# A vision tower kernel: the base positions of the second choice are picked by POOL, those of the first by DVE

## The chip, the cores and the metric

The kernel runs on one core of one Trainium2 chip. The metric is device time in microseconds, the median of the runs. The engines are PE (TensorE), DVE (VectorE), ACT (ScalarE), POOL (GpSimd) and SP (SyncE, which only issues DMAs).

## The reference

Four images of 64x64 pixels and 64 channels pass through a tokenizer, an attention layer and a mixture of experts. Cut to what matters here:

```
h = linear(depthwise_conv3x3(batchnorm(x)))          # 4096 tokens per image, 64 wide
h = concat(cls_token, h)
h = h + attention_with_decay_mask(layernorm(h))
xf = layernorm(h)
logits = xf @ Wr + br                                # 64 experts
topk_logits, topk_idx = top_k(logits, 2)
gates = softmax(topk_logits)
out = sum over experts e of combine[:, e] * (relu(xf @ W1[e] + b1[e]) @ W2[e] + b2[e])
h = h + out
```

## The kernel before

The work has two stages. The **first stage** (up to about 330 us) goes over the tokens in GROUPS = 16 groups; a group has TILES = 8 tiles of 128 tokens (four tiles of each of two images). Per group it does the convolution, the attention step with a running state, the second norm, the router's logits, the choice of two experts for each token, and the position of each token in a list per expert. Each token's row is then written to its position in `slot_rows` in DRAM. The **second stage** reads these lists unit by unit, runs the experts' two matmuls on them, first for all first choices (pass a, results scattered to `second_rows`), then for all second choices (pass b, results scattered to `out`).

The first stage is a software pipeline that is written out by hand. `pipeline(*stages)` steps i from -1 to GROUPS + MAX_LAG - 1, and in each step an engine's stages run in the listed order, each for group i - lag. Every engine runs its own instruction stream strictly in order; the streams are tied together by semaphores. On DVE the order in one step is:

```
(2, sums2), (2, center2), (3, tops), (3, gaps), (3, indices), (2, roots2), (3, indices_float),
(2, scaled2), (3, one_hots), (3, earlier_tiles), (0, sums1), (0, center1),
(1, masked(0)), (3, ranked), (1, masked(1)), (3, counted), (1, states(0, 2)),
(1, states(2, STEPS)), (0, roots1), (0, scaled1), (0, cls_rest), (3, picked), (3, slots_summed),
(1, residual), (3, slots_out)
```

The steps that find the positions of group g are these:
- `one_hots` (L1232) writes `hot`, bf16, [128, tile, choice, expert]: for each token a 1 at each of its two experts.
- PE's `ranks` (L693, L697) multiplies `hot` by a triangle and by ones; `ranked` (L1041) adds the running counts `cnt` and writes `base_of`, [128, 2 x 64]; `counted` (L1045) moves `cnt` on. `ranked` raises s_pos to 5g + 1. PE's `products` (L727) waits for it, as it needs the bank that `ranked` has read.
- `picked` (L1092) multiplies `hot` by `base_of`, broadcast over the 8 tiles, into `pick`: 1024 elements per partition. `slots_summed` (L1097) sums `pick` over the experts into `posf`, two positions per token.
- `slots_out` (L1104, L1105) adds the rank within the group, and writes the slot numbers `posi` and a column of the row.
- POOL scatters the eight tiles of rows by eight indirect DMAs (L582). It waits for s_rows and for s_pos at 5(g + 1), the end of `slots_out`.

On POOL, ahead of the scatters of group 10, stand a wait for the first images' convolutions and three memsets (L573, L575, L576) of the rows that pad the lists; ahead of those of group 15 stands `pad_ends` (L566), which waits for DVE's `padding` and scatters the pad rows. `residual` (L1240) adds the attention's output to h after PE's `project` (L759), and starts the second norm of that group.

After the last group DVE computes tables (L1065 to L1348); they go to DRAM and back into one partition by DMAs on ACT's queue (L1586, L1588). SP's loads of the second stage (L508, L516), ACT's copies of weights (L1635) and PE's work wait for the tables; SP and PE also wait until all scatters of the first stage have landed. PE fills some waits with `keep_busy` (L804), matmuls whose results nobody reads.

Of the kernel before, what the change touches and what calls it, by code (L numbers as in the profile page):

```python
# [21 lines left out]
ALU = mybir.AluOpType  # L22
# [19 lines left out]
E, HID = 64, 128  # L42
K2 = 2
# [93 lines left out]
def tower(nc, x, cls_rows, consts, bn, conv_w, conv_b, lin_w, lin_b, wqkv, bqkv_col, bqkv_row,  # L137
          wr, br_row, experts, b2_row, out):
    with ExitStack() as ctx:
        def sb(name, shape, dt=F32):  # L140
            return ctx.enter_context(nc.sbuf_tensor(name, shape, dt))
# [4 lines left out]
        def sem(name):  # L146
            return ctx.enter_context(nc.semaphore(name))
# [60 lines left out]
        hot = sb("hot", [P, TILES, K2, E], BF16)  # L208
        pick = sb("pick", [P, TILES, K2, E])
        same = sb("same", [P, K2, TILES, TILES])  # L210
        prior = sb("prior", [P, K2, TILES])
        base_of = sb("base_of", [P, K2 * E])
# [55 lines left out]
        def all_tiles(ap, n=E):  # L268

            return ap.unsqueeze(1).to_broadcast([P, TILES, n])  # L270
# [52 lines left out]
        s_topi = sem("s_topi")  # L323
        s_hot = sem("s_hot")
        s_prior = sem("s_prior")
        s_tail = sem("s_tail")
        s_rank = sem("s_rank")
        s_count = sem("s_count")
        s_move = sem("s_move")
        s_pos = sem("s_pos")  # L330
# [38 lines left out]
        POS, LN, SQ, TAIL, ROWS = 5, 4, TILES + 1, 2, 3  # L369
# [34 lines left out]
        def home(g):  # L404
            return g % HOMES
# [46 lines left out]
        def cls_after(eng, *names):  # L452
            eng.wait_ge(cls_step, max(CLS.index(n) for n in names) + 1)
# [101 lines left out]
        @block.gpsimd  # L555
        def _(pool):
            cls_after(pool, "posi")
            nc.gpsimd.indirect_dma_start(slots, bass.IndirectOffsetOnAxis(cposi[0:B, 0:1], 0),
                                         crow[0:B, :], None).then_inc(cls_sent, 16)

            def pad_ends():

                pool.wait_ge(s_tbl, PADS)
                pool.wait_ge(pads_set, 3)

                nc.gpsimd.indirect_dma_start(  # L566
                    slots, bass.IndirectOffsetOnAxis(pad_at[0:EXT, 0:1], 0),
                    pad_rows.rearrange("p n c -> p (n c)"), None).then_inc(padded, 16)

            for g in range(GROUPS):  # L570
                if g == GPP + 2:
                    pool.wait_ge(s_conv, 2 * GPP)
                    pool.memset(pad_rows, 0.0).then_inc(pads_set, 1)  # L573
                    pool.wait_ge(pads_set, 1)
                    pool.memset(pad_rows[:, :, DEST:DEST + 1], FAR).then_inc(pads_set, 1)  # L575
                    pool.memset(pad_rows[:, :, RANK1:RANK1 + 1], FAR).then_inc(pads_set, 1)  # L576
                if g == GROUPS - 1:
                    pad_ends()
                pool.wait_ge(s_rows, ROWS * (g + 1))
                pool.wait_ge(s_pos, POS * (g + 1))  # L580
                for t in range(TILES):
                    nc.gpsimd.indirect_dma_start(  # L582
                        slots, bass.IndirectOffsetOnAxis(posi[home(g)][:, t:t + 1], 0),
                        rows[home(g)][:, t, :], None).then_inc(s_sent[home(g)], 16)
            last_slot = pool.alloc_register("last_slot")
            pool.reg_mov(last_slot, SLOTS1 - 1)
            last_out = pool.alloc_register("last_out")
            pool.reg_mov(last_out, OUT_ROWS - 1)

            def send_a(n, r):  # L590
                wanted = pool.snap(units_ready)
                pool.wait_ge(a_y, wanted)
                pool.reg_add(units_ready, units_ready, 1)
                for k in range(UB):
                    nc.gpsimd.indirect_dma_start(  # L595
                        slots1, bass.IndirectOffsetOnAxis(ydst[r][:, k:k + 1], 0), xin[r][:, k, :], None,
                        bounds_check=last_slot, oob_is_err=False).then_inc(a_sent[r], 16)

            def send_b(n, r):
                wanted = pool.snap(units_ready)  # L600
                pool.wait_ge(b_y, wanted)
                pool.reg_add(units_ready, units_ready, 1)
                for k in range(UB):
                    nc.gpsimd.indirect_dma_start(  # L604
                        out_rows, bass.IndirectOffsetOnAxis(ydst[r][:, k:k + 1], 0), xin[r][:, k, ACC:ROW1], None,
                        bounds_check=last_out, oob_is_err=False).then_inc(b_sent[r], 16)
            units_ready = pool.alloc_register("units_ready")
            for send in (send_a, send_b):
                pool.reg_mov(units_ready, 1)
                with pool.Fori(0, LAPS) as n:  # L610
                    for r in range(RING):
                        send(n, r)
# [265 lines left out]
        def _(v):  # L878
# [210 lines left out]

            def picked(g):  # L1090
                v.wait_ge(s_pos, POS * g + 1)
                v.tensor_tensor(pick[:].rearrange("p t k e -> p t (k e)"), hot[:].rearrange("p t k e -> p t (k e)"),  # L1092
                                all_tiles(base_of[:], K2 * E), ALU.mult).then_inc(s_pos, 1)

            def slots_summed(g):
                v.wait_ge(s_pos, POS * g + 2)
                v.tensor_reduce(posf[:], pick[:], AX.X, ALU.add).then_inc(s_pos, 1)  # L1097

            def slots_out(g):
# [144 lines left out]
            def move_on():  # L1244

                def m(n):
# [19 lines left out]
# [3 lines that stand above are left out]
                     (1, residual), (3, slots_out))  # L1269

# [431 lines left out]
```

## Time and profile before

| what | us |
|---|---|
| median of 3 runs | 775.64 |
| lowest, highest run | 773.54, 776.57 |
| the profiled execution | 774.62 |
| its span | 772.5 |
| PE busy | 653.4 |
| DVE busy | 560.1 |
| ACT busy | 465.5 |
| POOL busy | 463.5 |

The span is the time from the first to the last instruction in the profile; the execution's own time is a little longer. Busy times are sums over the span; they do not tell in which stage an engine is late. PE's busy time holds the `keep_busy` matmuls.

### The profile page before, as it was taken

What the parts mean: (1) busy time and instruction counts of PE and PEld (TensorE: products, weight loads), DVE (VectorE), ACT (ScalarE), POOL (GpSimd) and SP (SyncE); (2) the same over time, 40 slices, a digit from 0 to 9 for tenths busy, and PEclk for the clock granted to TensorE, in tenths of its full rate; (3) what the DMA queues carried; (4) which work ended last, traced back from release to release, by engine and by line L of the source; (5) the groups of instructions that cost most, each with busy time, mean ns of one, the idle gap of its engine ahead of it and who ended that gap; (6) DMA issues with size and microseconds to landing.
All of it is one profiled execution on the core that took longest, in us unless ns stands there. A gap on an engine that the chain in (4) does not pass through costs nothing.

```text
span 772.5 us, 18362 instructions
## 1 busy us (share of the span) xinstructions
PE 653.4 (85%) x4964; PEld 443.3 (57%) x4964; DVE 560.1 (73%) x2430; ACT 465.5 (60%) x1591; POOL 463.5 (60%) x457
## 2 busy tenths in 40 slices
PE   2598889999999873779999799989999999999920
PEld 1244556556655553357676566666577777777710
DVE  5246899999999988747677568887198998497520
ACT  3568766766676643069999567776266666365300
POOL 0000354566558555727777777777277777777775
PEclk9899999999999986799999888999999999597665
DMA  8312299991000260323433233320422322232200
GB/s 283 95 29 57 69 227 162 176 154 36 21 18 21 93 276 18 89 55 86 99 83 79 73 76 76 79 52 21 116 57 75 83 81 74 70 79 80 68 16 0
DMA packets 85343, 65.66 MB, mean 85 GB/s; under 512 B 34888, under 2 KB 76643, under 8 KB 84947
## 3 DMA queue, kind: packets, MB, share of 16 engines
q1 hardware_dynamic: 69826, 45.77, 28.1%
q0 software_dynamic: 14464, 18.94, 8.6%
q8 instruction: 31, 0.51, 0.3%
q14 instruction: 44, 0.36, 0.2%
q10 hardware_dynamic: 978, 0.08, 0.1%
HBM read 30.33 MB, written 33.24 MB: 82 GB/s over the span
## 4 chain that ended last, share of the span: by engine, by line
PE 45%; ACT 16%; POOL 12%; issue 9%; DVE 9%; DMA 4%; ACTq 3%; SPq 1%; POOLq 0%; DVEq 0%
PE ps_conv L670 10%; POOL out L604 10%; PE ps_turn L804 8%; PE ps_q L840 6%; PE ps_k L840 5%; ACT img L1607 3%; ACT img L1597 3%; PE ps_v L759 2%; PE ps_o L749 2%; PE ps_o L742 2%; PE ps_q L705 2%; DMA img<-img 2%; PE ps_q L776 2%; ACT work L1635 1%; DVE ssum L1128 1%
## 5 line engine op out<-in xcount | busy, mean ns | idle before, releaser
L582 POOL DMA_INDIRECT slot_rows<-rows,posi x128 | 144.1, 1125 | 135.8 <-DVE rows L1105 99.2
L604 POOL DMA_INDIRECT out<-img,ydst x160 | 156.6, 979 | 63.2 <-issue 46.6
L595 POOL DMA_INDIRECT second_rows<-img,ydst x160 | 156.4, 978 | 61.4 <-issue 45.4
L1416 DVE SCALAR_TENSOR_TENSOR img<-b2s,img 64x64 f32<-64x64 f32 (+1 forms) x544 | 148.2, 283 | 42.2 <-ACT img L1597 31.9
L804 PE MATMUL ps_turn<-kc 128*128 128x512 f32 x306 | 172.8, 666 | 6.1 <-DVE rows L1105 3.5
L1635 ACT COPY work<-wall 128x192 f32 x216 | 58.6, 348 | 56.9 <-issue 48.5
L1516 ACT ACTIVATE norms<-norms 128x64 f32<-128x64 f32 x256 | 61.6, 242 | 17.4 <-DVE norms L1140 17.3
L804 PEld LDWEIGHTS ps_turn<-kc 128*128 128x128 f32 x306 | 52.7, 205 | 25.1 <-issue 20.4
L1597 ACT ACTIVATE img<-img 128x64 f32<-128x64 f32 x160 | 56.8, 426 | 0.0
L1423 DVE SCALAR_TENSOR_TENSOR img<-ps_v,img 128x64 f32<-128x64 f32 x160 | 34.3, 277 | 23.8 <-PE ps_v L854 22.9
L670 PE MATMUL ps_conv<-img,wtap 128*64 128x512 f32 x192 | 46.8, 640 | 4.0 <-DMA img<-img 4.0
L1516 ACT ACTIVATION_READ_ACCUMULATOR norms<-norms 128x1 f32 x256 | 48.0, 187 | 0.0
L1362 DVE SCALAR_TENSOR_TENSOR img<-kc,img,dense 128x64 f32<-128x64 f32 x160 | 36.1, 279 | 14.0 <-DMA img<-slot_rows 13.8
L1423 DVE SCALAR_TENSOR_TENSOR img<-ps_p,img 128x64 f32<-128x64 f32 x160 | 34.4, 277 | 13.8 <-PE ps_p L854 13.2
L670 PE MATMUL ps_conv<-wall,wtap 128*64 128x512 f32 x192 | 43.0, 596 | 0.0
L1607 ACT COPY img<-ps_conv 65x512 f32<-65x512 f32 x40 | 23.1, 578 | 32.2 <-PE ps_conv L822 32.2
L840 PEld LDWEIGHTS ps_q<-img,work 65*128 65x128 f32 x272 | 36.1, 211 | 11.2 <-ACT img L1607 9.8
L840 PEld LDWEIGHTS ps_q<-img,norms 65*128 65x128 f32 x272 | 34.7, 204 | 11.6 <-ACT img L1607 10.9
L840 PE MATMUL ps_q<-img,work 65*128 65x64 f32 (+1 forms) x272 | 38.3, 298 | 3.5 <-ACT img L1607 2.7
L840 PEld LDWEIGHTS ps_k<-img,work 65*128 65x128 f32 x272 | 34.1, 201 | 11.0 <-ACT img L1607 9.6
L840 PE MATMUL ps_q<-img,norms 65*128 65x64 f32 (+1 forms) x272 | 37.3, 292 | 3.5 <-ACT img L1607 2.7
L822 PEld LDWEIGHTS ps_conv<-kc,img 128*65 128x65 f32 x160 | 20.8, 147 | 33.1 <-issue 21.9
(255 smaller groups left out, 1353.9 us busy)
## 6 DMA issues: line engine op xcount, KB each, us to landing
second_rows<-empty SPq DMA_DIRECT2D x1, 10800.0 KB, 86.2
img<-second_rows SPq DMA_DIRECT2D x40, 270.0 KB, 3.0
wall<-experts SPq DMA_DIRECT2D x1, 6144.0 KB, 19.4
img<-slot_rows SPq DMA_DIRECT2D x96, 35.5 KB
second_rows<-img,ydst POOLq DMA_INDIRECT x160, 2.4
out<-img,ydst POOLq DMA_INDIRECT x160
img<-slot_rows SPq DMA_DIRECT2D x128, 17.8 KB
work<-x SPq DMA_DIRECT2D x4, 512.0 KB, 6.6
```

The lines of the kernel that those rows point to most:

```text
L582: nc.gpsimd.indirect_dma_start(slots, bass.IndirectOffsetOnAxis(posi[home(g)][:, t:t + 1], 0), rows[home(g)][:, t, :], None).then_inc(s_se ...
L595: nc.gpsimd.indirect_dma_start(slots1, bass.IndirectOffsetOnAxis(ydst[r][:, k:k + 1], 0), xin[r][:, k, :], None, bounds_check=last_slot, o ...
L604: nc.gpsimd.indirect_dma_start(out_rows, bass.IndirectOffsetOnAxis(ydst[r][:, k:k + 1], 0), xin[r][:, k, ACC:ROW1], None, bounds_check=las ...
L670: m = pe.matmul(ps_conv[b * C:(b + 1) * C, :], wtap[:, j, b, :], pass_view(g, j, b), start=j == 0, stop=j == PASSES - 1, skip_group_check= ...
L804: pe.matmul(ps_turn[:, :], ident, kc[:, 0:W], start=True, stop=True)
L840: m = pe.matmul(bank[:, k * span:(k + 1) * span], wst[r % 4][0:ONE + 1, k, 0:HID], xT[r % 2][0:ONE + 1, k * span:(k + 1) * span], start=Tr ...
L1416: m = v.scalar_tensor_tensor(acc, b2s[half, bass.ds(e, C)], weight(block_)[half], acc, ALU.mult, ALU.add)
L1423: m = v.scalar_tensor_tensor(acc, (ps_v, ps_p)[r % 2][:, k * C:(k + 1) * C], weight(k), acc, ALU.mult, ALU.add)
L1516: act.activation(sq_[:, t, :], xc_[:, t, :], ACT.Square, accum_out=sums[:, 1, t:t + 1]).then_inc(s_sq, 1)
L1597: m = act.activation(xin[r][:, k, ACC:ROW1], xin[r][:, k, 0:C], ACT.Identity, scale=xin[r][:, k, STD:STD + 1], bias=xin[r][:, k, MEAN:MEAN ...
L1607: act.copy(xT[r % 2][0:ONE + 1, :], (ps_conv, ps_tok)[r % 2][0:ONE + 1, :]).then_inc(copied, 1)
L1635: m = act.copy(wst[r % 4][:, k + first, :], wall[:, bass.ds(e, WCOLS)])
```

## The change

`picked` is split by choice. DVE does choice 0, 512 elements per partition. POOL does choice 1, 512 elements, in a new function `picked_second(g)` that is called at the head of each group's part of POOL's stream: behind the scatters of group g - 1 (and behind the memsets at g = 10), ahead of `pad_ends` (at g = 15) and of the scatters of group g. It waits for `ranked(g)`. `slots_summed(g)` waits for both halves, the second by a new semaphore `s_second`.

```diff
+        s_second = sem("s_second")
...
+            def picked_second(g):
+                pool.wait_ge(s_pos, POS * g + 1)
+                pool.tensor_tensor(pick[:, :, 1, :], hot[:, :, 1, :], all_tiles(base_of[:, E:K2 * E]), ALU.mult
+                                   ).then_inc(s_second, 1)
+
             for g in range(GROUPS):
                 if g == GPP + 2:
                     pool.wait_ge(s_conv, 2 * GPP)
...
+                picked_second(g)
                 if g == GROUPS - 1:
                     pad_ends()
                 pool.wait_ge(s_rows, ROWS * (g + 1))
...
             def picked(g):
                 v.wait_ge(s_pos, POS * g + 1)
-                v.tensor_tensor(pick[:].rearrange("p t k e -> p t (k e)"), hot[:].rearrange("p t k e -> p t (k e)"),
-                                all_tiles(base_of[:], K2 * E), ALU.mult).then_inc(s_pos, 1)
+                v.tensor_tensor(pick[:, :, 0, :], hot[:, :, 0, :], all_tiles(base_of[:, 0:E]), ALU.mult
+                                ).then_inc(s_pos, 1)

             def slots_summed(g):
                 v.wait_ge(s_pos, POS * g + 2)
+                v.wait_ge(s_second, g + 1)
                 v.tensor_reduce(posf[:], pick[:], AX.X, ALU.add).then_inc(s_pos, 1)
```

## Rows read from the trace of the kernel before

**Rows 1.** Page, part 1: busy us (share of the span) xinstructions of each engine.
```profile
PE 653.4 (85%) x4964; PEld 443.3 (57%) x4964; DVE 560.1 (73%) x2430; ACT 465.5 (60%) x1591; POOL 463.5 (60%) x457
```

**Rows 2.** Chain of waits, one round, 228 to 244 us: start us, us, what.
```profile
228.24 5.30 PE ps_conv L670 x24
...
237.67 0.29 DVE base_of L1041
...
243.77 5.30 PE ps_conv L670 x24
```

**Rows 3.** Timeline of DVE: start us, us, instruction [idle before <-releaser].
```profile
135.10 0.17 DVE L1105 TENSOR_TENSOR rows<-posf,prior 128x8 f32<-128x8 f32 x1
...
142.59 0.69 DVE L1128 TENSOR_REDUCE ssum<-h 128x8 f32<-128x512 f32 x1 [0.34 <-ACT h L1570]
...
146.90 0.69 DVE L1154 TENSOR_TENSOR norms<-norms,ssum 128x512 f32<-128x512 f32 x1
147.51 1.22 DVE L1092 TENSOR_TENSOR pick<-hot,base_of 128x1024 f32<-128x1024 bf16 x1
148.76 1.22 DVE L1097 TENSOR_REDUCE posf<-pick 128x16 f32<-128x1024 f32 x1
...
150.63 0.17 DVE L1105 TENSOR_TENSOR rows<-posf,prior 128x8 f32<-128x8 f32 x1
```

**Rows 4.** Timeline of POOL, first and last of the eight scatters of group 3.
```profile
136.05 1.36 POOL L582 DMA_INDIRECT slot_rows<-rows,posi  x1 [4.21 <-DVE rows L1105]
...
146.40 0.96 POOL L582 DMA_INDIRECT slot_rows<-rows,posi  x1 [0.30 <-issue]
```

**Rows 5.** Timeline of POOL: last scatter of group 9, and the memsets.
```profile
239.55 0.96 POOL L582 DMA_INDIRECT slot_rows<-rows,posi  x1 [0.30 <-issue]
240.51 3.90 POOL L573 MEMSET img<- 65x4544 f32 x1
244.47 0.21 POOL L575 MEMSET img<- 65x64 f32 x1
244.55 0.25 POOL L576 MEMSET img<- 65x64 f32 x1
```

**Rows 6.** Timeline of DVE: slots_summed of group 10.
```profile
241.91 1.22 DVE L1097 TENSOR_REDUCE posf<-pick 128x16 f32<-128x1024 f32 x1
```

**Rows 7.** Timeline of PE: turn_hn2 behind a long wait.
```profile
281.39 1.11 PE L768 MATMUL ps_turn<-kc,norms 128*128 128x128 f32 x4 [3.37 <-DVE norms L1154]
```

**Rows 8.** Windows: stretch, its length, busy us of each engine, PEclk, DMA, GB/s.
```profile
281.40:286.50 5.10, 4.94 (x36) 4.12 (x36) 2.67 (x6) 0.69 (x1) 4.18 (x4) 0.51 0.37 133
```

**Rows 9.** Timeline of POOL: last scatter of group 13, first two of group 14.
```profile
303.59 0.96 POOL L582 DMA_INDIRECT slot_rows<-rows,posi  x1 [0.30 <-issue]
304.85 0.96 POOL L582 DMA_INDIRECT slot_rows<-rows,posi  x1 [0.30 <-issue]
307.60 1.42 POOL L582 DMA_INDIRECT slot_rows<-rows,posi  x1 [1.79 <-issue]
```

**Rows 10.** Timeline of DVE: groups 14 and 15.
```profile
302.42 1.22 DVE L1097 TENSOR_REDUCE posf<-pick 128x16 f32<-128x1024 f32 x1
...
311.94 1.22 DVE L1097 TENSOR_REDUCE posf<-pick 128x16 f32<-128x1024 f32 x1
...
313.28 0.16 DVE L1105 TENSOR_TENSOR rows<-posf,prior 128x8 f32<-128x8 f32 x1
...
315.20 0.21 DVE L1088 TENSOR_SCALAR pad_at<-pad_f,kc 128x1 uint32<-128x1 f32 x1
```

**Rows 11.** Chain of waits, end of the first stage.
```profile
316.92 0.94 POOL slot_rows L566
...
327.70 2.31 DMA slot_rows<-rows,posi
...
330.15 1.05 SPq L508
```

**Rows 12.** Timeline of ACT: the first weights copied.
```profile
330.93 1.11 ACT L1635 COPY work<-wall 128x192 f32 x4 [25.85 <-issue]
```

## The prediction

> **What bounds the kernel now.** I read the busy times first [rows 1]: no engine is full over the whole span, so the answer must come from the stage the edit touches, the sixteen groups that end near 330 us. There I read the chain of waits for one round [rows 2]. One round is 15.53 us (taps at 228.24, next taps at 243.77). The chain of that round is PE and ACT but for one piece on DVE, from sums1 (L1128) to ranked (L1041, 237.67), which PE's products wait for. Neither picked (L1092) nor slots_summed (L1097) is on it. The DVE timeline says why [rows 3]: DVE is nearly full, but it waits 0.34 us for h2 ahead of L1128 in each round, so its work between ranked and the next sums1 has 0.34 us to spare and no more. Then POOL. Its 463.5 us [rows 1] of 772.5 look like room, but what counts is when it is free, so I read its timeline beside DVE's: the eight scatters of a group run from 136.05 to 147.36 (146.40 + 0.96) [rows 4], and DVE begins picked of the next group at 147.51 [rows 3]. POOL is thus freed 0.15 us before the work that it is to be given.
>
> **What is removed.** picked falls from 128x1024 (1.22 us) to 512 elements per partition. The nearest row for that is the 128x512 tensor_tensor L1154, 0.69 us, the next instruction 0.61 us behind it [rows 3]. DVE saves about 0.57 us in each of 16 groups, 9.1 us in all if every one were on the path. In steady rounds neither it nor what follows it up to sums1 is on the chain: the saving would only lengthen the wait of 0.34 us at L1128 [rows 2, 3]. What hides it is PE's and ACT's work on the next h2. I cost this saving at nothing; if PE's cover were gone it would be worth up to 9.1 us.
>
> **What POOL gets: x.** No POOL tensor_tensor is in the trace. The nearest POOL row is the memset: 4544 elements per partition in 3.90 us, 0.858 ns each [rows 5]. One stream of 512 elements at that rate is 0.44 us: the lower bound. Two inputs and an output, one after another, are three streams, 1.32 us; with 0.2 us of fixed cost (the 64-element memset, 0.21 us in all) the upper bound is 1.5 us. I take x = 1.2 us, nearer the upper end, since the form has three streams.
> The Trainium skill, GPSIMD Engine Reference, section Performance versus the Vector engine, gives 4497 ns for a tensor_tensor of 2048 fp32 elements; a quarter of it is an estimate of 1.12 us, and the sum would be 0.2 us lower by it.
>
> **The steady rounds.** The new instruction stands in POOL's queue behind the eight scatters of the group before, and slots_summed now waits for it. That closes a loop through both engines: slots_out (L1105 ends 135.27) to the first scatter at 136.05, 0.78 us; the scatters, 11.31; x; a semaphore step, 0.06 (as between the memsets, 244.41 to 244.47); then from slots_summed's start to the end of L1105, 148.76 to 150.80, 2.04. Sum 14.19 + x [rows 3 to 5]. The round takes 15.53, so the loop sets the round only where x is over 1.33 us. At 1.2 slots_summed starts at 147.36 + 1.2 + 0.06 = 148.62, not later than today's 148.76: cost nothing. At x = 1.5 it costs 0.17 us a round, some 2 us over 11 rounds.
> One more cost is possible, since both halves want to run in the same 1.2 us. If they run one after the other, slots_summed starts at 148.15 + 1.2 + 0.06 = 149.41, 0.65 us late; 0.34 of it goes into the wait at L1128, and 0.31 us a round is left, 3.1 us over ten rounds. Bounds 0 and 3.1; no row decides, and I take the middle, 1.5.
> The Trainium skill, SBUF — State Buffer, section Who interferes with whom, has it that a VectorE instruction with two SBUF inputs and a GpSimd instruction that reads SBUF exclude each other. By that rule the sum would have 3.1 here, without it 0; no row of the kernel before has such a pair.
>
> **Group 10.** There POOL's queue has the memsets of the pad rows (L573 to L576) ahead of picked_second(10). They run from 240.51 to 244.80 [rows 5]. Today they are covered: nobody waits for POOL then. After the edit picked_second(10) ends at 244.80 + x and slots_summed(10) starts at 244.86 + x = 246.06, against 241.91 [rows 6]: 4.15 us late. What is queued behind it on DVE is residual, the second norm, tops, indices and one_hots, for which PE waits, and sums1, with its 0.34 us of slack. 4.15 - 0.34 = 3.8 us. PE would be idle for part of that ahead of turn_hn2 (L768). The one such wait that the trace has, 3.37 us ahead of 281.39, was followed by a granted clock of 0.51, the 1.2 of the two levels, from 281.4 to 286.5 [rows 7, 8]. If that happens here, up to 5.1 x 0.49 = 2.5 us of PE's work is lost, part of it under waits; I leave it for the range.
>
> **The tail.** From group 13 on rounds have no new image work, and DVE gets ahead of POOL. The last scatter of group 13 ends at 303.59 + 0.96 = 304.55 and those of 14 follow at once at 304.85 [rows 9]; POOL has a backlog, which today costs little, as DVE does not wait for it. DVE starts slots_summed(14) at 302.42 and slots_summed(15) at 311.94 [rows 10]. After the edit both wait for POOL:
> - picked_second(14) runs 304.55 to 305.75; slots_summed(14) starts at 305.81 instead of 302.42, L1105 ends 1.51 later (311.94 to 313.44 is 1.50), at 307.32;
> - the scatters of 14 start 0.78 later, 308.10, and take 11.31: 319.41;
> - picked_second(15) ends at 320.61, slots_summed(15) starts at 320.67 instead of 311.94.
> Late by 8.7 us, or 6.3 + 2x. DVE's sums and POOL's scatters of one group and the next, which overlapped, now run one after another.
> What hangs on L1105 of group 15 (end 313.44): padding and the tables on DVE, then the table's two DMAs on ACT's queue, after which ACT copies its first weights at 330.93 [rows 12]; and PE's keep_busy. On POOL, the pad scatter waits for pad_at (315.20 + 0.21, so 2.0 after 313.44); from its start at 316.92 to the landing of the last scatter at 330.01 is 13.1 us. The second stage starts when both have arrived: SP's load at 330.15 [rows 10, 11]. The table is not later than 330.1, but cannot be much earlier, since ACT's own load of it stands ahead of 330.93 and SP's took 1.05 us: some 16.4 us after 313.44, and the POOL path would arrive 2.0 + 0.4 + 13.1 = 15.5 after it. So the table decides and 8.7 us pass through whole, less a few tenths: 8.5. I see nothing past 330 us that would take the delay back.
>
> **The sum.** 0 (steady) + 1.5 (both halves exclude each other in part) + 3.8 (group 10) + 8.5 (tail) = 13.8 us. The profiled execution took 774.62 us, its span is 772.5 (2.1 us lie around it); 774.6 + 13.8 = 788.4. The median of the runs, 775.64, is 1.0 above the profiled one, well within what runs differ by (773.54 to 776.57); 0.5% (3.9 us) is about what a measurement of this kernel can tell from no change.
>
> **Rivals.**
> - *POOL is much slower than its memset suggests*, x of 2 us or more (bf16 input, strided output). For: its scatters and memset say nothing on two inputs. Against: the three-stream bound of 1.5. The loop then sets each round: 14.19 + x - 15.53 is 0.66 us at x = 2, 7.3 over 11 rounds, and 8.9 + 3x = 14.9 instead of 12.5 for the rest: 774.6 + 22.2 = 797; at x = 3 it is 811. Chance 0.17.
> - *The delays are partly given back*: group 10's wait is swallowed as the rounds after it close up, or the tail's by POOL's scatters going faster when spread. For: group 14's own scatters hold a gap of 1.79 us today [rows 9] that may vanish (already not in my 11.31). Against: no round has slack but 0.34. About half of the sum stays: 774.6 + 6.9 = 781.5. Chance 0.1.
> - *Not slower.* The place is the head of POOL's queue: if picked_second did not have to sit out the scatters ahead of it, for instance if a POOL scatter is only issued and the tensor work runs beside it, DVE would find the second half done. Then DVE gains its 0.57 us in the groups whose picked is on the path, 12, 14 and 15: 1.7 us, 773. It decides if POOL can start before 302.4 in group 14. Against it: the memset starts at 240.51, the very moment at which the scatter in front (239.55 + 0.96) ends [rows 5]. Chance 0.05.
> - *My forecast*, POOL's queue order costs a few us at group 10 and most in the last two groups: 0.68.
>
> **Range and chances.** Forecast alone: low end x = 0.44, no exclusion, 8.9 + 1.3 = 10.2, so 785; high end x = 1.5 with 2.0 for the loop, 3.1, 2.5 for the clock and 1.5 if group 14's gap stays, 13.4 + 9.1 = 22.5, so 797. To keep 8 in 10 I take 783 to 798, which leaves outside the slow rival beyond x = 2, the middle one and the last. Slower by over 0.5% is the forecast, the first two rivals: 0.94; within 0.5%: 0.04; faster: 0.02.
>
> **What would show it.** POOL has 16 tensor_tensor rows, 128x512, of 1.1 to 1.3 us each; DVE's L1092 group falls to about 0.68. slots_summed is released by POOL in groups 10, 14 and 15, for about 3.5, 3 and 5 us or more; in steady rounds by a few tenths at most. The steady round stays within 15.5 to 15.9 us. The gap between the last two L1105 goes from 9.5 to about 15 us, and SP's first load moves from 330 to about 344. From there to the end all takes what it took. I am wrong if x is far from 1.2 (all terms move by it, steady ones most), if DVE never waits for POOL at 302, or if the later stages change their length.

## The result, and the profile after

The changed kernel takes 799.88 us (median of 4 runs, 796.99 to 802.88) against 775.45 for the kernel before: ratio 1.0311, 95% interval 1.0282 to 1.0341. Here and below, ratios are taken from those runs of a kernel that lie within 1.5% of its fastest run. It is slower, as forecast, but by 24.4 us where 13.8 were forecast, and 1.9 us above the range. The profiled execution took 801.21 us with a span of 799.1, 26.6 longer than the one of before.

The page of the changed kernel, span and busy times, answers to [rows 1]:

```profile
span 799.1 us, 18396 instructions
PE 649.5 (81%) x4964; PEld 440.9 (55%) x4964; DVE 568.2 (71%) x2430; ACT 467.2 (58%) x1591; POOL 486.3 (61%) x473
```

DVE gave away 16 x 0.54 us, 8.6, and yet is 8.1 us busier. As its work has become less, single instructions of it must have become longer. The timelines of DVE and POOL in one round of the changed kernel show where; they answer to [rows 3] and [rows 4]:

```profile
148.47 2.20 DVE L1162 TENSOR_TENSOR norms<-norms,ssum 128x512 f32<-128x512 f32 x1
150.60 0.68 DVE L1099 TENSOR_TENSOR pick<-hot,base_of 128x512 f32<-128x512 bf16 x1
151.31 1.22 DVE L1105 TENSOR_REDUCE posf<-pick 128x16 f32<-128x1024 f32 x1
...
153.18 0.17 DVE L1113 TENSOR_TENSOR rows<-posf,prior 128x8 f32<-128x8 f32 x1
```

```profile
147.96 0.96 POOL L589 DMA_INDIRECT slot_rows<-rows,posi  x1 [0.30 <-issue]
148.94 1.17 POOL L573 TENSOR_TENSOR pick<-hot,base_of 128x512 f32<-128x512 bf16 x1
154.13 1.42 POOL L589 DMA_INDIRECT slot_rows<-rows,posi  x1 [4.01 <-DVE rows L1113]
```

scaled1 (L1162, L1154 before) takes 2.20 us where it took 0.69. It ends 0.56 us after POOL's tensor_tensor does (150.67 against 150.11), and picked follows it. The chain of waits, which left DVE at ranked before [rows 2], now goes through scaled1 to PE's turn_hn:

```profile
148.47 2.21 DVE norms L1162
150.68 0.04 issue
150.73 0.66 PE ps_turn L691 x4
...
153.17 3.15 PE ps_conv L677 x13
```

Where the two executions part is read from the end of slots_out (start + length of L1105 before, L1113 after), group by group:

```
stretch                          before   after   difference (us)
slots_out of group 0 (at)         86.65   86.02     -0.6
group 1 to 9, eight steps, each   15.53   16.54     +7.4 in all (the first 16.67, one 15.68)
group 9 to 10                     15.52   19.58     +4.1
group 10 to 11                    17.07   19.63     +2.6
group 11 to 13                    31.52   32.74     +1.2
group 13 to 14                    11.39   14.87     +3.5
group 14 to 15                     9.51   15.54     +6.0
slots_out(15) to SP's first load  17.97   16.68     -1.3
first load to the end            441.1   444.85     +3.8
sum                                                +26.6 (+26.7 by rounded lines)
```

The three waits that the prediction named are there. These are the rows of DVE's slots_summed of groups 10, 14 and 15; they answer to [rows 6] and [rows 10]:

```profile
252.76 1.22 DVE L1105 TENSOR_REDUCE posf<-pick 128x16 f32<-128x1024 f32 x1 [4.61 <-POOL pick L573]
...
320.52 1.22 DVE L1105 TENSOR_REDUCE posf<-pick 128x16 f32<-128x1024 f32 x1 [4.04 <-POOL pick L573]
...
336.06 1.22 DVE L1105 TENSOR_REDUCE posf<-pick 128x16 f32<-128x1024 f32 x1 [6.58 <-POOL pick L573]
```

Group 10 waits behind the memsets as forecast, the timeline of POOL (compare [rows 5]):

```profile
247.33 3.91 POOL L579 MEMSET img<- 65x4544 f32 x1
251.29 0.21 POOL L581 MEMSET img<- 65x64 f32 x1
251.38 0.26 POOL L582 MEMSET img<- 65x64 f32 x1
251.50 1.16 POOL L573 TENSOR_TENSOR pick<-hot,base_of 128x512 f32<-128x512 bf16 x1
```

The second stage starts at a lower granted clock. First the windows of the changed kernel from SP's first load on, then those of the kernel before for the same stretches:

```profile
354.30:364.30 10.00, 6.80 (x26) 4.69 (x24) 3.24 (x24) 5.34 (x18) 0.00 (x0) 0.72 0.23 45
364.30:374.30 10.00, 10.00 (x51) 7.71 (x51) 6.12 (x39) 7.36 (x23) 5.87 (x6) 0.77 0.37 83
374.30:384.30 10.00, 10.00 (x60) 7.08 (x59) 6.98 (x44) 9.71 (x32) 7.56 (x9) 1.00 0.37 86
```

```profile
331.40:341.40 10.00, 7.42 (x38) 4.58 (x37) 4.24 (x30) 6.41 (x22) 0.00 (x0) 0.86 0.25 45
341.40:351.40 10.00, 10.00 (x63) 7.35 (x62) 7.23 (x47) 9.53 (x31) 7.65 (x8) 1.00 0.43 95
```

### The profile page after: what moved, and what is told of

Its sections match the earlier page's. It is cut to its first block, busy times and chain, and to the rows that moved or that the text cites. A ratio compares the mean times of both kernels' runs of the same rounds, so it can differ in the third digit from the quotient of the medians.

```text
span 799.1 us, 18396 instructions
## 1 busy us (share of the span) xinstructions
PE 649.5 (81%) x4964; PEld 440.9 (55%) x4964; DVE 568.2 (71%) x2430; ACT 467.2 (58%) x1591; POOL 486.3 (61%) x473
## 4 chain that ended last, share of the span: by engine, by line
PE 34%; POOL 20%; ACT 15%; issue 12%; DVE 10%; DMA 4%; ACTq 3%; SPq 1%; DVEq 0%; POOLq 0%
POOL out L611 14%; PE ps_conv L677 8%; PE ps_turn L811 6%; POOL slot_rows L589 4%; PE ps_q L847 4%; PE ps_k L847 3%; ACT img L1605 3%; ACT img L1615 3%; DVE norms L1162 3%; PE ps_v L766 2%; ACT img L1624 2%; PE ps_q L712 1%; DMA img<-img 1%; ACTq L1638 1%; PE ps_q L783 1%
## 5 line engine op out<-in xcount | busy, mean ns | idle before, releaser
L589 POOL DMA_INDIRECT slot_rows<-rows,posi x128 | 144.7, 1131 | 98.6 <-DVE rows L1113 62.6
L602 POOL DMA_INDIRECT second_rows<-img,ydst x160 | 158.2, 989 | 63.8 <-issue 45.4
L611 POOL DMA_INDIRECT out<-img,ydst x160 | 158.3, 989 | 61.0 <-issue 46.0
L811 PE MATMUL ps_turn<-kc 128*128 128x512 f32 x306 | 170.8, 659 | 10.6 <-DVE rows L1113 9.5
L1431 DVE SCALAR_TENSOR_TENSOR img<-ps_p,img 128x64 f32<-128x64 f32 x160 | 34.3, 277 | 17.1 <-PE ps_p L861 16.6
L573 POOL TENSOR_TENSOR pick<-hot,base_of 128x512 f32<-128x512 bf16 x16 | 18.7, 1168 | 38.8 <-DVE base_of L1048 38.5
L847 PEld LDWEIGHTS ps_k<-img 65*128 65x128 f32 x272 | 33.4, 198 | 12.4 <-ACT img L1615 11.9
```

Of the source, the lines that this page charges most:

```text
L602: nc.gpsimd.indirect_dma_start(slots1, bass.IndirectOffsetOnAxis(ydst[r][:, k:k + 1], 0), xin[r][:, k, :], None, bounds_check=last_slot, o ...
L611: nc.gpsimd.indirect_dma_start(out_rows, bass.IndirectOffsetOnAxis(ydst[r][:, k:k + 1], 0), xin[r][:, k, ACC:ROW1], None, bounds_check=las ...
L811: pe.matmul(ps_turn[:, :], ident, kc[:, 0:W], start=True, stop=True)
L847: m = pe.matmul(bank[:, k * span:(k + 1) * span], wst[r % 4][0:ONE + 1, k, 0:HID], xT[r % 2][0:ONE + 1, k * span:(k + 1) * span], start=Tr ...
L1431: m = v.scalar_tensor_tensor(acc, (ps_v, ps_p)[r % 2][:, k * C:(k + 1) * C], weight(k), acc, ALU.mult, ALU.add)
```

## Experiments

Theory A: a POOL tensor_tensor and a DVE instruction with two SBUF inputs exclude each other, and in steady rounds this holds scaled1. Theory B: the rounds are longer only because slots_summed waits for POOL's queue. The kernel before, run again beside each group of experiments, took 774 to 787 us, more scattered than at first; in about half the profiled executions, of kernels of all kinds, one or two of the steps between groups 5 and 7 take 2 to 5 us more (see the end). So ratios are against the runs of the kernel before made beside each run, and the theories are told apart by single steps in the traces.

**POOL's half after DVE's.** In picked_second:

```diff
-                pool.wait_ge(s_pos, POS * g + 1)
+                pool.wait_ge(s_pos, POS * g + 2)
```

> POOL's half waits for DVE's half (s_pos 5g + 2) instead of for ranked alone. Theory A (a POOL tensor_tensor and a DVE instruction with two SBUF inputs exclude each other, and it is scaled1 and picked that are held in steady rounds, which closes a loop of 16.54 us): scaled1 is no longer held (0.69 us in every round), the round falls from 16.54 to about 15.9 us, and the whole is 5 to 9 us below the changed kernel, 791 to 795. Theory B (no exclusion; the rounds are longer only because slots_summed waits for POOL's queue): POOL's half starts later than now, so nothing is gained, 800 to 808. Groups 10, 14 and 15 stay as late as they are by both.

Measured: 797.21 us, ratio 1.0252 (1.0203 to 1.0301). scaled1 is 0.69 us in every round, and the steps of groups 2 to 9 are 15.88 us. The timeline of DVE:

```profile
148.23 0.69 DVE L1162 TENSOR_TENSOR norms<-norms,ssum 128x512 f32<-128x512 f32 x1
148.84 0.69 DVE L1099 TENSOR_TENSOR pick<-hot,base_of 128x512 f32<-128x512 bf16 x1
150.88 1.22 DVE L1105 TENSOR_REDUCE posf<-pick 128x16 f32<-128x1024 f32 x1 [1.35 <-POOL pick L573]
```

A later start of POOL's half shortens the round by 0.66 us; theory B cannot have that. The wait moves from inside scaled1 to slots_summed, where only 15.88 - 15.53 = 0.35 us of it count. As a whole the run is above the 791 to 795 expected. The kernel before, run beside it, was 3.9 us slower than at first (779.4 against 775.45), which would cover it. Group 0's slots_out is also 1.6 us later than in the changed kernel (87.58 against 86.02), but it varies from 86.0 to 88.0 between runs in which nothing ahead of it differs, so this can't be put down to the edit.

**The half done twice.** DVE picks all 1024 elements as in the kernel before, and slots_summed waits for DVE alone. POOL repeats choice 1 into a scratch tile. One wait is added, ahead of one_hots, so that DVE does not overwrite `hot` while POOL still reads it. The edit against the changed kernel, cut:

```diff
-                pool.tensor_tensor(pick[:, :, 1, :], hot[:, :, 1, :], all_tiles(base_of[:, E:K2 * E]), ALU.mult
+                pool.tensor_tensor(pick2[:], hot[:, :, 1, :], all_tiles(base_of[:, E:K2 * E]), ALU.mult
...
-                v.wait_ge(s_second, g + 1)
...
+                    v.wait_ge(s_second, g)
```

> DVE picks all 1024 elements as before and waits for nobody; POOL does the second half once more, at the same place in its queue, into a scratch tile that nobody reads. Theory A: scaled1 is held as in the changed kernel, for some 1.5 us in most rounds of groups 2 to 9, and the loop is as long as there plus the 0.54 us of the full picked: rounds of about 17.1 us, the time 785 to 795, with no waits of 4 us at groups 10, 14 and 15. Theory B: nothing waits for POOL, rounds of 15.5 us, 775 to 778 (the tail's scatters 1 to 2 us later).

Measured: 790.34 us, ratio 1.0172 (1.0124 to 1.0220). Nobody uses the result, and the trace has no wait of one_hots on POOL; still most steps of groups 2 to 9 are about 16.41 us. The first two are 17.06 (scaled1 held for 2.10) and 16.42. From then on it is picked that is held. DVE, then POOL:

```profile
148.84 0.69 DVE L1162 TENSOR_TENSOR norms<-norms,ssum 128x512 f32<-128x512 f32 x1
149.45 2.53 DVE L1100 TENSOR_TENSOR pick<-hot,base_of 128x1024 f32<-128x1024 bf16 x1
```

```profile
149.72 1.18 POOL L574 TENSOR_TENSOR pick<-hot,base_of 128x512 f32<-128x512 bf16 x1
```

picked takes 2.53 instead of 1.22 us. Theory B (15.5 us) falls. The expected 17.1 us a round was too much: where scaled1 starts 0.88 us ahead of POOL's row, as here, it gets through and only picked is held.

**Memsets in its place.** As above, but POOL runs two memsets of 640 elements, which read nothing; the wait ahead of one_hots is not needed:

```diff
-                pool.tensor_tensor(pick[:, :, 1, :], hot[:, :, 1, :], all_tiles(base_of[:, E:K2 * E]), ALU.mult
-                                   ).then_inc(s_second, 1)
+                for n in range(2):
+                    if g or n:
+                        pool.wait_ge(s_second, 2 * g + n)
+                    pool.memset(pick2[:], 0.0).then_inc(s_second, 1)
```

> As the run with the doubled half, but POOL does two memsets of 640 elements (together about 1.15 us) that read nothing from SBUF. Theory A (the exclusion needs a POOL instruction that reads SBUF): scaled1 keeps 0.69 us, rounds of 15.5 us, 775 to 778. Rival A2 (any POOL instruction other than a scatter holds DVE): as the doubled half, 785 to 795. Theory B: 775 to 778.

Measured: 782.3 us, ratio 1.0039 (1.0004 to 1.0075); the 775 to 778 expected were missed, but the kernel before, run beside it, took 779.4. POOL is busy at the same moment and for longer, and DVE does not feel it. DVE, then POOL:

```profile
146.55 0.69 DVE L1164 TENSOR_TENSOR norms<-norms,ssum 128x512 f32<-128x512 f32 x1
147.16 1.22 DVE L1102 TENSOR_TENSOR pick<-hot,base_of 128x1024 f32<-128x1024 bf16 x1
```

```profile
146.99 1.34 POOL L577 MEMSET pick<- 128x640 f32 x2
```

Steps of 15.53 us but for two of 20.18 and 18.22 (to groups 6 and 7), no instruction held. So it is not enough that POOL is busy at that moment. The two POOL instructions differ in that the tensor_tensor reads SBUF and the memset does not; they differ in other ways too, and no other reader was tried.

**Half of picked left out.** The kernel before, but DVE picks choice 0 and nobody picks choice 1; in its place stands a constant that sends the second choices' rows beyond the lists, so that the second stage has other work:

```diff
+            v.memset(pick[:], FAR / E)
...
-                v.tensor_tensor(pick[:].rearrange("p t k e -> p t (k e)"), hot[:].rearrange("p t k e -> p t (k e)"),
-                                all_tiles(base_of[:], K2 * E), ALU.mult).then_inc(s_pos, 1)
+                v.tensor_tensor(pick[:, :, 0, :], hot[:, :, 0, :], all_tiles(base_of[:, 0:E]), ALU.mult
+                                ).then_inc(s_pos, 1)
```

> DVE picks the first choice only and nobody picks the second: the positions of the second choice are left out (a constant beyond the list, so pass a sends no rows to second_rows and only the first stage is to be read). The saving on DVE by itself: 0 in steady rounds if PE and ACT cover it (rounds stay 15.53 us), 1 to 2 us in the last groups, so L1105's last instance at about 311.7 instead of 313.3. If DVE were the bound of the rounds it would be 6 to 9 us earlier.

Measured: one run, 775.75 us, of which only the first stage is read. The steady steps stay at 15.53 us; the saving turns into waits. The timeline of DVE, where residual now waits for PE:

```profile
147.48 0.69 DVE L1093 TENSOR_TENSOR pick<-hot,base_of 128x512 f32<-128x512 bf16 x1
148.20 1.22 DVE L1098 TENSOR_REDUCE posf<-pick 128x16 f32<-128x1024 f32 x1
149.72 0.75 DVE L1241 SCALAR_TENSOR_TENSOR h<-ps_v,kc,h 128x512 f32<-128x512 f32 x1 [0.30 <-PE ps_v L759]
```

The last two steps are 10.87 and 8.99 us against 11.39 and 9.51: 0.52 us each. By these steps, all that the change could have won is about 1 us. (In this execution one step, to group 6, was 2.3 us longer, so the last slots_out came at 313.9 and not at 311.7.)

**The split in groups 10, 14 and 15 alone.** picked_second, DVE's half and the wait only there, elsewhere the full picked:

```diff
+                if not (g in (10, 14, 15)):
+                    return
...
```

> The split is made in groups 10, 14 and 15 alone; in the others DVE picks all. Groups 2 to 9 back at 15.53 us. Left are the wait behind the memsets (about 4 us, and some 2 more if PE falls to the lower clock), and the two tail waits (9.5 us on the last slots_out). The last L1105 12 to 17 us later than before, the whole 12 to 17 us above the kernel before, ratio 1.016 to 1.022. If the exclusion were the larger part of the cost, as a rival has it, it would be under 8 us.

Measured: 795.55 us, ratio 1.0170 (1.0115 to 1.0224). slots_summed waits as in the changed kernel:

```profile
253.26 1.22 DVE L1112 TENSOR_REDUCE posf<-pick 128x16 f32<-128x1024 f32 x1 [4.66 <-POOL pick L575]
...
316.23 1.22 DVE L1112 TENSOR_REDUCE posf<-pick 128x16 f32<-128x1024 f32 x1 [3.97 <-POOL pick L575]
...
331.70 1.22 DVE L1112 TENSOR_REDUCE posf<-pick 128x16 f32<-128x1024 f32 x1 [6.52 <-POOL pick L575]
```

The steps: 19.61 to group 10, 14.80 to 14, 15.48 to 15. The step from 10 to 11 is 16.74 here, no longer than before.

**The split in all others.** The same with the condition turned round (g not in (10, 14, 15)).

> The split is made in all groups but 10, 14 and 15. Groups 2 to 9 as in the changed kernel (16.54 us where 15.53 were), groups 11 to 13 some 1 to 3 us longer, no long waits on POOL. The whole 8 to 13 us above the kernel before, ratio 1.010 to 1.017. Together with the run of groups 10, 14 and 15 it should make up the 24 us of the changed kernel; if the sum falls short, the parts feed each other.

Measured: 789.28 us, ratio 1.0110 (1.0068 to 1.0151). In groups 2 to 5 steps of 16.54 with scaled1 at 2.2 us as in the changed kernel; 15.55 from 9 to 10; 18.21 from 10 to 11. The two parts multiply to 1.0170 x 1.0110 = 1.0282, which by the intervals can't be told from the changed kernel: 1.0288 when it was run again, 1.0311 at first. So the long waits and the rest are of like size. One term feeds on both: the step from 10 to 11 is 16.74 with the first part, 18.21 with the second, and 19.63 with both.

**picked_second(10) ahead of the memsets.**

```diff
+                picked_second(g)
                 if g == GPP + 2:
                     pool.wait_ge(s_conv, 2 * GPP)
...
-                picked_second(g)
```

> The changed kernel with picked_second(10) ahead of the memsets instead of behind them. slots_summed(10) no longer waits 4.6 us; the step from group 9 to 10 falls from 19.6 to about 16.5 us, and if the clock fell only through that wait, the step from 10 to 11 from 19.6 to 17.1 or 18.1 too. The whole 4 to 6 us below the changed kernel, 794 to 797 on a chip like its own.

Measured: 800.33 us, ratio 1.0260 (1.0217 to 1.0303) with 779.15 for the kernel before beside it, so some 4 us below the 1.0311 of the changed kernel, but only 2 below its 1.0288 when that was run again, and the intervals overlap. The steps show the gain: the one to group 10 is 16.55 (19.58 in the changed kernel), the one to 11 is 18.23 (19.63), 4.4 us together. So 18.23 - 17.07 = 1.2 us of the step to 11 come from group 11's own tensor_tensor, and 1.4 more are there only when the wait at 10 comes first.

**Among the scatters.** picked_second(g) ahead of the seventh scatter of group g - 1 (the fifth for group 15); that of group 0 stays where it is:

```diff
-                picked_second(g)
+                if g == 0:
+                    picked_second(g)
...
                 for t in range(TILES):
+                    if g + 1 < GROUPS and t == (4 if g + 1 == GROUPS - 1 else 6):
+                        picked_second(g + 1)
                     nc.gpsimd.indirect_dma_start(
```

> The split in all groups, but picked_second(g) stands in POOL's queue among the scatters of group g - 1: ahead of its seventh scatter (ahead of the fifth for group 15, at the head for group 0). It then runs while DVE does masked, counted and states, which read PSUM for one input, and ends before scaled1 starts. If the cost of the change is its place in the queue (both by being late and by what it holds), nearly all of it goes: rounds of 15.53 us, no wait of slots_summed on POOL, the whole within 3 us of the kernel before, ratio 0.996 to 1.004. If POOL's arithmetic costs by itself, rounds stay above 16 us.

Measured: 787.13 us, ratio 1.0105 (1.0059 to 1.0151), not within 1.004. The steady steps are 15.52 or 15.53 us but for one of 15.72 and one of 17.25, nothing is held in them, and the waits of slots_summed are 1.5 us in groups 14 and 15 alone: the place in the queue was the cost there. DVE, then POOL, in a steady round:

```profile
144.93 0.69 DVE L1194 TENSOR_TENSOR am<-ps_k,kc 128x512 f32<-128x512 f32 x1
```

```profile
144.92 1.16 POOL L573 TENSOR_TENSOR pick<-hot,base_of 128x512 f32<-128x512 bf16 x1 [1.19 <-DVE base_of L1051]
```

This DVE tensor_tensor has two inputs as scaled1 has, but one of them is in PSUM. It runs wholly beside POOL's and takes its 0.69 us. What is left: 1.4 us on the step to 11, where one instruction of the tables is held after all (64 elements, 0.23 us when it is not held):

```profile
256.26 1.77 DVE L1260 SCALAR_TENSOR_TENSOR move<-cnt,kc 128x64 f32<-128x64 f32 x1
```

Then 0.9 us on each of the last two steps, probably as POOL's backlog is longer by x each; 3.1 us on the start of the second stage, as in the changed kernel (101.7 us to the first half block, see the next run); and pass b, 229.7 us where the others have 223 to 226. Its first 22.5 us ran at a granted clock of 0.62, against 0.85 to 1.00 in the others. The expectation had not counted the clock of the second stage.

**The changed kernel again, and with a longer filler.** keep_busy(4) for keep_busy(2) ahead of the second stage.

> The changed kernel itself once more, as the reference for the three runs beside it. By both theories about 1.03 of the kernel before, rounds of 16.54 us from group 2 on, and slots_out of group 15 about 24 us later than in the kernel before.

> The changed kernel with keep_busy(4) for keep_busy(2) ahead of the second stage. In it PE idled 2.5 us between the filler and the first unit, and the granted clock was 0.73 and 0.76 in the first 20 us of the second stage, 1.00 after; the stretch from SP's first load to the first half block was 101.8 us against 98.6 before. If that idle time is what lowers the clock, the filler brings the 20 us to 0.9 or more and the stretch to about 99 us: 2 to 3 us faster than the changed kernel beside it. If the clock falls for another reason, nothing changes or it is 1 us slower.

Measured: 801.37 us, ratio 1.0288 (1.0189 to 1.0387), and with the filler 802.49, 1.0289 (1.0179 to 1.0399). The filler lifts the clock nearly as expected. Windows of the run with it, from SP's first load on:

```profile
359.10:369.10 10.00, 8.82 (x40) 5.30 (x40) 4.21 (x30) 6.38 (x21) 0.00 (x0) 0.85 0.23 45
369.10:379.10 10.00, 10.00 (x61) 7.09 (x60) 6.91 (x44) 9.51 (x31) 7.19 (x8) 1.00 0.41 90
```

From SP's first load to the first half block are 99.98 us, against 101.96 without it and 98.61 in the kernel before. So 2 of the 3.3 us go when PE is kept busy ahead of the first unit, with the units unchanged. They are not seen in the medians, as the runs of either kernel lie 6 to 9 us apart.

The loss is not a mark of the change, though. The run with the memsets, where nothing is held and DVE waits for nothing new, has 101.37 us for the same stretch, and starts it like this:

```profile
340.20:350.20 10.00, 8.59 (x25) 4.96 (x23) 3.28 (x24) 4.94 (x17) 0.00 (x0) 0.50 0.24 45
```

There PE idled 5.22 us ahead of the two keep_busy and only 0.74 behind them. Nine profiled executions with the short filler have 101.4 to 102.0 us; only the kernel before (98.6) and the run without choice 1 (99.6) have less. The kernel before was profiled once with the short filler, so whether it escapes as a rule is not shown.

**Among the scatters, with the filler.**

> picked_second among the scatters, and keep_busy(4). Beside the run without the filler (787.1, ratio 1.0105) 2 to 3 us less if the idle PE is the cause of the slow start of the second stage: ratio 1.005 to 1.009. Pass b's start at a clock of 0.62 in that run is not touched by the filler; if it was chance, another 5 us go, ratio 1.000 to 1.003.

Measured: ten runs from 777.89 to 797.82, median 789.6, which is 1.0% above the 781.87 of the kernel before. The ratio of 1.0009 (0.9947 to 1.0070) rests on the four shortest of them and leaves out the six of 789 us and more, so it says little. In the profiled run the stretch to the first half block is 99.25 us, 2.4 less than without the filler. As a whole, neither a gain over the run without it nor a return to the time of before is shown.

**The kernel before with the filler.**

> The kernel before with keep_busy(4). Its second stage started at 0.86 already, so at most 1 us is to be had, or the filler delays the first unit by up to 2 us: ratio 0.998 to 1.003.

Measured: 779.96 us, ratio 0.9976 (0.9929 to 1.0024), and 99.1 us to the first half block. No difference that can be told. No version ran clearly faster than the kernel before.

## Why the prediction was wrong

The span grew by 26.6 us where the sum had 13.8. By the table above, 5.9 of the 12.8 us between them are the steady rounds (7.4 where 1.5 stood), 3.8 groups 11 to 13, and 3.8 the second stage; the rest cancels.

- **Direction.** Slower through POOL's queue order, and so it came.
- **x.** 1.2 us taken, 1.168 measured (median). The size is right; that it comes from three streams, as the prediction argued from the memset, no run tested.
- **What is removed.** Costed at nothing; the run without the other half confirms it: 0 in steady rounds, 0.52 us in each of the last two.
- **Group 10.** 3.8 us forecast, 4.1 measured (19.58 - 15.52). With picked_second ahead of the memsets 3.0 of it go; the 1.0 left there is the held scaled1.
- **The tail.** 8.7 us late on slots_out(15), 8.5 with the shorter table path; measured 9.5 and, with 1.3 less from there to SP's first load, 8.2. 0.65 us of the excess is group 14's scatters, 322.81 to 334.77, 11.96 us instead of 11.31: the gap inside them stayed, at 1.88 us, and the sum had left it out. The table was to decide when the second stage starts; in this execution the last scatter's landing does. The chain of waits, which answers to [rows 11]:

```profile
339.85 0.96 POOL slot_rows L567
...
350.60 2.23 DMA slot_rows<-rows,posi
...
352.98 1.06 SPq L509
```

The pad scatter L567 starts 2.27 us after the end of slots_out(15), near the 2.4 of the prediction, where it was 3.48 before (316.92 - 313.44) as POOL had a backlog. That is the 1.3 us. In the second profiled execution of the changed kernel the table does come last, and the stretch is 17.63 us, 0.3 less than before. So 8.2 to 9.2 us pass through, where 8.5 were forecast.
- **The steady rounds: the step that failed.** The prediction named the exclusion, and priced it as if only picked's two halves could meet, "slots_summed starts at 148.15 + 1.2 + 0.06 = 149.41, 0.65 us late; 0.34 of it goes into the wait at L1128, and 0.31 us a round is left". POOL's half comes free at 147.36, 0.15 us before picked but within scaled1 (146.90 to 147.59) [rows 3, 4]. scaled1 has two SBUF inputs too, and it is ahead of picked in DVE's order. Held, it delays PE's turn_hn, and puts all of DVE's work up to slots_summed behind POOL. The loop of the prediction, 14.19 + x, then has another term. From the rows above: 0.78 (slots_out to the first scatter), 11.33 (scatters), 0.02, 1.17 (x), 1.20 (from the end of the tensor_tensor, 150.11, to slots_summed, 151.31: the rest of scaled1 and picked), 2.04 = 16.54 us. The forecast's 14.19 + 1.17 = 15.36 lacked the 1.20 (it had 0.06). 1.01 us a round, 7.4 us over groups 1 to 9, where 1.5 was in the sum for all rounds. When POOL is made to start after picked, the price is 0.35 us a round, near the 0.31 that the prediction had worked out: its sum fits that kernel, and not the one it was made for.
- **Groups 11 to 13**, 3.8 us, were not in the sum. In group 11 the tables for moved lists (L1265 to L1269) are held, 1.2 us (18.21 and 18.23 against 17.07). Another 1.4 comes only where the wait of group 10 is there too: PE waited 2.40 and 2.88 us in turn, and the granted clock was 0.74 in 260 to 266 and 0.83 in 266 to 276; with picked_second ahead of the memsets it was 1.00 from 253 to 273. The last 1.2 us are in the step to 12 (16.69 against 15.33), where scaled1 took 2.24 us again, less 0.1 in the step to 13; in the second profiled execution it took 1.06 and the step 15.62. The prediction had left up to 2.5 us for the clock to its range.
- **"From there to the end all takes what it took"** failed: +3.8 us, 3.2 of them before the first half block (101.8 against 98.6), at a granted clock of 0.72 and 0.77 where it was 0.86 and 1.00. PE idled 2.53 us ahead of the first unit, 1.38 before. As the run with the memsets has nearly the same loss, how much of it the change causes stays open.

The Trainium skill, SBUF — State Buffer, section Who interferes with whom, states the exclusion for a VectorE instruction with two SBUF inputs and a GpSimd instruction that reads SBUF, not one that only writes it. The runs agree on both sides: 0.69 to 2.2 us for scaled1 beside the tensor_tensor, 0.69 beside the memsets, and 0.69 for a tensor_tensor with one input in PSUM beside POOL's. By that rule the prediction should have gone through every two-input instruction near the place and not through the edited one alone. The estimate of 1.12 us, a quarter of the 4497 ns of the Trainium skill, GPSIMD Engine Reference, section Performance versus the Vector engine, is near the 1.17 of the trace, though here one input is bf16.

What stays open: why programs with POOL's tensor_tensor have slower scatters (below), how much of the second stage's loss belongs to the change, and whether the 1.4 us behind the wait of group 10 are the clock's alone.

## What to carry to other kernels

When work goes to POOL, write its start time beside the other engine's timeline, and list every instruction there that could be held, not only the one that was split. A queue that is idle 40% of the time (POOL is busy for 60% of the span) is of no use if it is idle at the wrong time: POOL's half stood behind 11 us of scatters that hang on the result of the group before. And look at the granted clock of the stage that follows whenever the idle time ahead of it changes, in more than one execution.

## What the runs showed that was not expected

The hold begins before POOL's instruction does in the profile. In the changed kernel, the timelines of DVE and of POOL:

```profile
266.03 0.23 DVE L1265 TENSOR_TENSOR move<-move,cnt 128x64 f32<-128x64 f32 x1
266.29 1.84 DVE L1267 TENSOR_TENSOR move<-move 128x64 f32<-128x64 f32 x1
268.16 0.22 DVE L1269 TENSOR_TENSOR cnt<-cnt,move 128x64 f32<-128x64 f32 x1
```

```profile
265.88 0.97 POOL L589 DMA_INDIRECT slot_rows<-rows,posi  x1 [0.30 <-issue]
266.88 1.16 POOL L573 TENSOR_TENSOR pick<-hot,base_of 128x512 f32<-128x512 bf16 x1
```

L1267 has 64 elements, took 0.23 us in the kernel before, and should be over at 266.52, 0.36 us before the recorded start of the tensor_tensor. It ends at 268.13, 0.09 us after POOL's end at 268.04. So, by the recorded times, DVE was shut out at least 0.36 us early, while the last scatter was still in its row, and a POOL instruction of 1.17 us can cost DVE 1.6. The other traces narrow it down. Where POOL's tensor_tensor follows a scatter, every DVE instruction with two SBUF inputs that starts 0.02 to 0.63 us ahead of POOL's row is held (scaled1, picked and the tables, in eight profiled executions), and none that starts 0.69 us or more ahead is: in the changed kernel with the longer filler L1267 starts 0.63 us ahead and takes 1.88 us, with picked_second ahead of the memsets it starts 0.69 us ahead and takes 0.22. Behind the memsets it is otherwise, in the one case that there is: in the run with the half done twice, centering in the second norm has two SBUF inputs too, starts 0.49 us ahead of POOL's row of group 10, and is not held. DVE, then POOL, whose row is 1.23 us here where 1.16 to 1.18 are usual:

```profile
253.38 0.69 DVE L1148 SCALAR_TENSOR_TENSOR norms<-ssum,h 128x512 f32<-128x512 f32 x1
```

```profile
253.87 1.23 POOL L574 TENSOR_TENSOR pick<-hot,base_of 128x512 f32<-128x512 bf16 x1
```

So the early start goes with the scatter ahead, as far as one case can tell. Whoever lists what a POOL instruction behind a scatter may hold should start the list 0.7 us ahead of its row.

POOL's scatters are slower in every program that has the tensor_tensor: the median of those of pass a is 982 to 984 ns against 972, the mean of passes a and b 987 to 991 against 978 to 980 in the kernels without it, the one with memsets among them. Three tensor_tensors in the whole program are enough (989 in the run of groups 10, 14 and 15), and none runs during the two passes. That is 10 ns each, some 5 us of POOL's time over all 448; whether it costs any time of the kernel is not shown.

In seven of the fourteen profiled executions, of kernels of all kinds, one or two steps between groups 5 and 7 were 2 to 5 us longer (20.48 and 18.20 us in the kernel before with the filler). In the run with memsets, PE stood still for 2.8 us there with no releaser in the trace. The 10.8 MB fill of second_rows is under way then (issued at 93 us; 86 us to landing in the first execution of the kernel before, 97 to 106 in those with the longer steps, but also 104 in one without); that it is the cause was not tried.
